# Causal attention: value products of two key blocks in a row, and the projections of finished chunks moved

**Trace summary.** How to read it: one execution, slowest core, us unless ns; L and a number is a source line. 1 busy time by engine, 2 the same in 40 slices (tenths; PEclk the granted TensorE clock), 3 DMA queues, 4 the chain that set the end, 5 groups by cost and what they waited for, 6 DMA issues and landing times. The chain is left out here.

```text
span 1795.2 us, 25021 instructions
## 1 busy us (share of the span) xinstructions
PE 1626.7 (91%) x8797; PEld 881.4 (49%) x8849; DVE 983.2 (55%) x2214; ACT 818.3 (46%) x1338; POOL 354.4 (20%) x492
## 2 busy tenths in 40 slices
PE   7889977999997997999699989998799987979998
PEld 2436653344433664446444555666333344545665
DVE  7663447887772334535553353446633447963444
ACT  5643333566665332433143333222688856743221
POOL 1314232222222523201330032001300100032000
PEclk9989987999998998999899989998899988989999
DMA  4642025010103201000000016553211024105544
GB/s 111 233 131 90 25 74 152 28 55 28 55 2 129 105 30 40 1 1 1 1 0 1 0 32 132 122 124 86 81 48 34 17 52 124 55 31 125 119 112 94
DMA packets 56221, 120.22 MB, mean 67 GB/s; under 512 B 8439, under 2 KB 35095, under 8 KB 51299
## 3 DMA queue, kind: packets, MB, share of 16 engines
q1 hardware_dynamic: 53628, 113.55, 23.3%
q0 software_dynamic: 2432, 5.00, 0.8%
q10 hardware_dynamic: 39, 0.07, 0.0%
HBM read 85.38 MB, written 19.96 MB: 59 GB/s over the span
## 5 line engine op out<-in xcount | busy, mean ns | idle before, releaser
L2471 DVE TENSOR_REDUCE a_most<-psum 128x1 f32<-128x512 f32 (+3 forms) x304 | 181.7, 655 | 31.0 <-PE psum L2317 20.3
L2429 ACT ACTIVATE a_probs<-psum 128x512 f32<-128x512 f32 (+1 forms) x304 | 155.4, 578 | 94.8 <-PE psum L2347 62.6
L3302 ACT ACTIVATE t_silu<-psum 128x512 f32<-128x512 f32 x136 | 81.2, 597 | 240.6 <-PE psum L3360 239.5
L3377 PEld LDWEIGHTS psum<-t_slot,t_hid 128*128 128x128 f32 x1024 | 132.1, 192 | 55.9 <-issue 49.7
L2730 ACT ACTIVATE ga_probs<-psum 128x1024 f32<-128x1024 f32 (+2 forms) x160 | 138.5, 951 | 24.3 <-PE psum L2644 24.2
L3473 DVE TENSOR_TENSOR t_prod<-t_silu,psum 128x512 f32<-128x512 f32 x104 | 71.5, 688 | 137.4 <-ACT t_silu L3302 137.4
L3377 PE MATMUL psum<-t_slot,t_hid 128*128 128x128 f32 x1024 | 134.4, 277 | 3.0 <-DVE t_hid L3464 3.0
L3360 PE MATMUL psum<-xnT,t_slot 128*128 128x512 f32 x256 | 131.2, 594 | 3.1 <-ACT t_silu L3302 3.1
L3365 PE MATMUL psum<-xnT,t_slot 128*128 128x512 f32 x256 | 130.7, 592 | 0.0
L2314 PE MATMUL psum<-a_ks,a_qs 96*128 96x512 bf16 (+3 forms) x384 | 119.7, 342 | 10.5 <-DMA a_qs<-a_most_parts 3.8
L3464 DVE TENSOR_TENSOR t_hid<-t_prod,t_spread 128x512 f32<-128x512 f32 x128 | 89.9, 705 | 37.5 <-DMA t_spread<-factors 31.0
(11 more groups left out here) (453 smaller groups left out, 3007.9 us busy)
## 6 DMA issues: line engine op xcount, KB each, us to landing
t_spread<-factors SPq DMA_DIRECT2D x64, 512.0 KB, 6.4
m_experts<-experts_dram SPq DMA_DIRECT2D x14, 768.0 KB, 9.1
c_halves<-xnT SPq DMA_DIRECT2D x48, 128.0 KB, 2.3
t_slot<-experts_dram SPq DMA_DIRECT2D x32, 192.0 KB, 5.2
a_qs<-scratch_q SPq DMA_DIRECT2D x16, 288.0 KB
a_ks<-scratch_k SPq DMA_DIRECT2D x24, 192.0 KB
ga_qs<-scratch_q SPq DMA_DIRECT2D x16, 288.0 KB
la_qs<-scratch_q SPq DMA_DIRECT2D x16, 288.0 KB
```

The costliest lines, as they stand in the source:

```text
L2429: act.activation(probs[:, (n * BLOCKS + b) % PROBS, h0:h0 + heads, 0:wide], src, ACT.Exp, scale=SCALE).then_inc(probs_ready, 1)
L2471: v.tensor_reduce(most[:, row, h0:h0 + heads, qt % KPH], src, AX.X, ALU.max).then_inc(max_read, 1)
L3377: ins = pe.matmul(core.psum[:, c, t * P:(t + 1) * P], left[:, t * P:(t + 1) * P], weights, start=pair < 0 and t == 0, stop=False, skip_gro ...
```

**Timings so far.**

| quantity | value |
|---|---|
| time, median of three | 1798.23 us |
| span of the profiled execution | 1795.2 us |
| TensorE busy | 1626.7 us (91%) |
| VectorE busy | 983.2 us (55%) |
| ScalarE busy | 818.3 us (46%) |
| exponentials of this stage (L2730) | 160 instructions, 138.5 us |
| value products of this stage (L2666) | 768 instructions, 82.8 us |
| score products of this stage (L2644) | 361 instructions recorded, 77.4 us |

**Reference program.**

```python
def global_latent_attn(x, wq, w_kv_down, w_k_up, w_v_up, wo):
    q = split_heads(x @ wq, H)
    latent = x @ w_kv_down
    k = split_heads(latent @ w_k_up, KVH)
    v = split_heads(latent @ w_v_up, KVH)
    q, k = (rope(q, BASE_G), rope(k, BASE_G))
    q, k = (qk_norm(q), qk_norm(k))
    k, v = (repeat_kv(k), repeat_kv(v))
    i = jnp.arange(x.shape[1])
    causal = i[:, None] >= i[None, :]
    return merge_heads(sdpa(q, k, v, causal)) @ wo

def sdpa(q, k, v, mask):
    scores = jnp.einsum('bhqd,bhkd->bhqk', q, k) / np.sqrt(HD).astype(np.float32)
    scores = jnp.where(mask, scores, jnp.float32(-1e+30))
    probs = jax.nn.softmax(scores, axis=-1)
    return jnp.einsum('bhqk,bhkd->bhqd', probs, v)
```

**Modification.** Before, the value products of block b - 2 follow the scores of every block b. After, they follow every second block: behind the scores of block b (odd) come the value products of blocks b - 3 and b - 2, and they now stand behind the turns and projections of that block instead of ahead of them. Chunks 0, 1 and 2 are turned for projection at block 9 of groups 4, 5 and 7 in the bank of the first half; before, chunk 0 was turned at block 4 of group 4 in the bank of the second half, and chunk 1 at block 9 of group 4.

```diff
-    PROJECT = {(GPB, KPH): (0, 1), (GPB, 2 * KPH + 1): (1, 0), (GROUPS - 1, 2 * KPH + 1): (2, 0)}
+    PROJECT = {(n, 2 * KPH + 1): (c, 0) for c, n in enumerate((GPB, GPB + 1, GROUPS - 1))}
...
                 if n and kt == 0:
                     pe.wait_ge(o_ready, 2 * (n - 1) + half + 1)
-                if kt == 0 and (n, half) == (GPB, 1):
-                    pe.wait_ge(y_added, 1)
-                if kt == 0 and (n, half) == (GPB + 1, 0):
-                    pe.wait_ge(y_added, 2)
+                if kt == 0 and half == 0 and n in (GPB + 1, GPB + 2):
+                    pe.wait_ge(y_added, n - GPB)
...
                     for u in range(first_unit[b], first_unit[b + 1]):
                         scores(n, u)
-                    if b >= LAG:
-                        values(n, b - LAG)
-                    elif n:
-                        values(n - 1, BLOCKS - LAG + b)
                     if b == TURN_A:
                         turn(n, 0)
                     if b == TURN_B and n:
...
                     if (n, b - 1) in PROJECT:
                         c, half = PROJECT[n, b - 1]
                         project(c, O_BANK[half])
+                    if b % LAG == LAG - 1:
+                        for k in range(b - LAG - 1, b - 1):
+                            if k >= 0:
+                                values(n, k)
+                            elif n:
+                                values(n - 1, BLOCKS + k)
```

**Effect.** New time over old: 1.0095, so slower.

| | before | after |
|---|---|---|
| time, median | 1797.67 us | 1817.45 us (1810.91 to 1819.38) |
| ratio | 1 | 1.0095, interval 1.0075 to 1.0115 |
| span of the profiled execution | 1795.2 us | 1817.6 us |
| one group of the stage (third) | 20.06 us | 22.40 us |
| the stage, first clearing of the value slots to the last root | 172.97 us | 191.11 us |

The change made the kernel slower by 1.0%, where 0.5% faster was forecast. The spans of the two profiled executions differ by 22.4 us, of which the stage accounts for 18.1. The profiled execution after reached the stage 3.9 us later than the one before, through code that is the same in both. It ran longer than the median, and those 3.9 us are left out of the account.

A forecast was written before the change was run, and what follows sets the result against it. The matrix engine was taken to set the pace; 12 us of saved mode changes, cut by scalar-engine starving to 1.1 us per group or 9 us in all, gave 1789.5 us, range 1785.5 to 1795.

The forecast's parts named there:

- a transpose in between: Where a transpose comes between products, the scalar engine was expected to starve; no separate size was given.
- TensorE sets the pace: In the stage's eight head groups, the matrix engine, busy 20.58 of 21 us, was taken as the limit.
- fewer changes of array mode: Six pairs of changes between score and value products fewer per group: 1.5 us, 12 us in eight groups.
- The size of one change of array mode: Start to start, 0.14 us lost from values to scores and 0.11 from scores to values.
- the sum over a group: Per head group, six pairs of changes at 0.25 us each were to save 1.5 us.
- ScalarE's remaining idle: Scalar engine idle per group: 2 us left instead of 3.3, a group of about 19.1 us, saving 1.1.
- The overlap at a pair: At full-width blocks, two value blocks (1.7 us) fit within scores three units ahead (about 2.8 us), just feeding both engines.
- The warned-of way to slower: Pairs starve the scalar engine at half of six pairs, masks late: group 0.8 us longer, about 1804.5 us; slower given 0.06.
- the moved projections are neutral: Same three projections in banks free by then: at most half a microsecond gained where one leaves the fifth group.

**Why the prediction was wrong.**

The main cause of the measured slowdown (1817.45 against 1797.67 us) is a wait of TensorE. At block 3 of each group but the first, the turn (the transpose on TensorE) of the previous group's second half now stands ahead of both value blocks, which run as a pair. It waits for a copy of VectorE that comes late, and TensorE idles 1.59 us with the value products it could have run standing behind it. With the copy made earlier and TensorE's order untouched, the wait fell to 0.19 us, the group from 22.40 to 21.00 us (20.06 before the change) and the kernel to 1808.0 us. Over the whole stage TensorE's wait for the copy adds up to 12.4 us after the change, in eight turns, of which the last (0.8 us) waited before the change as well; with the copy made earlier it was 2.1 us. That leaves some 11.6 of the stage's 18.1 us to this wait. With the turn moved one block later and all pairs kept, it took 1801.9 us. With the pairs put back ahead of the turns it took 1808.6 us.

**The order of a block was read as harmless.** This is the step that failed: the prediction worked from the lengths of products and never asked what the turn waits for. It named a transpose in between as a place where ScalarE starves, with no wait of TensorE and no price of its own. The profile before had the answer: VectorE's copy of the finished half started 1.87 us after TensorE had ended the half's last value product (1356.11 against 1354.24, when GpSimd, which waits for that product, went on). It stood behind a mask that waits for block 1's exponentials, and a full value block of 1.07 us, the scores of block 3 and a second value block filled that time. Single value blocks put behind the turns, without any pair, already cost 7.6 us (1804.8 us). There the wait was 0.61 us, as one value block still ran ahead of it.

**That TensorE sets the pace was wrong for the widest blocks.** The forecast credited 12 us to fewer changes of array mode and took losses off it, which needs TensorE to be the limit, as its busy share of 98% suggests. But in blocks 4 to 7 ScalarE makes eight exponentials in 7.44 us without a gap, before and after, and in every kernel tried it ran through these blocks without one. 0.93 us a unit is its own pace. TensorE's saved time went into waits. The chief ones of one group, first before, then after:

```profile
PEld psum L2644 <- ACT ga_probs L2730: 4.6, 8, 0.8
...
ACT ga_probs L2730 <- PE psum L2644: 2.8, 5, 1.3
```

```profile
PEld psum L2644 <- ACT ga_probs L2730: 6.1, 8, 0.8
ACT ga_probs L2730 <- PE psum L2644: 5.4, 4, 2.9
...
PE psum L2644 <- ACT ga_probs L2730: 1.8, 5, 0.4
...
PE psum L2672 <- DVE ga_o L2754: 1.6, 1, 1.6
```

(Total, times and longest wait in us.) The weight loads for the scores waited 4.6 us for ScalarE before and 6.1 after, while ScalarE in its turn went from 2.8 to 5.4 us of waiting for scores: each engine waits for the other at another block. TensorE's matmuls, for which the view before has no wait in that group, now stand idle for 3.4 us of it: 1.8 us for ScalarE and 1.6 for the copy. The Trainium skill (Perfetto Trace Analysis, Identifying the Most-Contended Engine) says that the matmul busy share is not a good measure of how close TensorE is to roofline. The traces agree: in the kernel with value pairs and both turns in blocks without a pair, TensorE was busy 0.96 us less per group (18.68 against 19.64), and the group was only 0.13 us shorter (19.93 against 20.06).

**The size of one change of array mode was right, the sum over a group was not.** Two value blocks in a row take 1.86 us from start to the next scores (1353.92 to 1355.78), against two times 1.00 before: 0.14 us less, as forecast. Two narrow score blocks, of 256 and 128 columns, took 0.87 us to their next value products before and 0.77 us in a row after, against a forecast of 0.11 us less. But the six pairs of changes in a group, forecast at 0.25 each or 1.5 us, lowered TensorE's busy time by only 0.61 us, and by 0.96 with both turns apart from the pairs. In the wide blocks TensorE now waits for ScalarE between scores. The Trainium skill (TensorEngine Tiling (Array Packing), Key Properties) says that a change of tiling mode drains the engine. The trace is in line with it, with 0.14 us lost from values to scores.

**ScalarE's remaining idle was forecast at 2 us per group and measured at 5.4.** The starting point was too high as well: 3.3 us were scaled from a neighbouring stretch, while the groups of 20.06 and 20.24 us themselves had 2.8 and 3.1 (ScalarE busy 17.24 and 17.15 us). Of the difference to before, 1.6 us is the gap ahead of block 4 (2.90 against 1.28), and 0.7 us the gap ahead of block 8 (0.84 against 0.15).

**The overlap at a pair left out the scores on both sides of it.** The prediction set 1.7 us of a pair against 2.8 us of exponentials and found both engines just fed. But TensorE can start the last unit's scores only when ScalarE has freed their place, and from then on three units, 2.8 us, are all that ScalarE has, the first of them begun some 0.1 us before. Ahead of block 8, those scores (0.44 us), the turn (0.53), the pair (1.86) and the next scores up to ScalarE's restart (0.70) took 3.53 us, from 1352.95 to 1356.48, and the gap was 0.84 us. With both turns in blocks that have no pair the same way took 3.10 us, from 1342.20 to 1345.30, and the gap was 0.40 us: a pair alone already outlasts the exponentials in hand. The group was 19.93 us, 0.13 less than before. By this, an estimate of 1 us in eight groups is all that pairs bring in steady groups here, where 9 were forecast.

**The warned-of way to slower had the right kind and the wrong culprit.** It named ScalarE starved by pairs, 0.8 us per group and 1804.5 us. Starved it was, but a group grew by 2.34 us, and mostly through a turn that waits. Its own terms, three pairs at 1 us less 1.5 us of saved changes, give 1.5 us and more per group and not 0.8. The pairs by themselves cost nothing in the steady groups (19.93 us with both turns apart from them, 20.06 before).

**That the moved projections are neutral was right.** The kernel before with that move alone took 1797.7 us against 1797.2 for the kernel before, ratio 1.0002.

**One loss was not looked at: the first group.** From the clearing of the value slots to the third group's value copy it took 25.23 us before and 27.76 after; it was about as long, 27.3 us, in the kernel with both turns apart, and ate the gain there. Nothing precedes it that could fill TensorE, and the first value products now stand behind block 3's scores instead of block 2's. Traces in which the clock came back sooner separate this in part. The kernel with only the second half's turn moved one block later has the same order in its first group as the changed kernel, and its mean granted clock there was 0.93 in place of 0.82: the first group took 26.11 us. With single value blocks ahead of the turns and the projections moved alone it took 24.97 us, also at 0.93. So the order costs about 1.1 us at the same clock, and the other 1.6 us went with the longer time at the lower clock. Each is one execution.

The account of the stage: 2.5 us in the first group, 2.4 us each in the next three (67.50 against 60.35 us), 4.6 in the two with projections and 3.9 to the end, 18.1 in all.

**What to carry to other kernels.**

TensorE ran its products in the program's order here and paid for one late operand with everything behind it, so before moving work past an instruction, find what that instruction waits for and what used to run in the wait. A busy share near 100% of TensorE does not show that it is the limit; look for stretches in which another engine runs without a gap, since savings elsewhere were worth nothing there in this case. When work is batched to save switches, check that the batch and whatever stands next to it, the producer's own steps before and behind it included, fit into what the consumer has in hand, here three units or 2.8 us against 3.1 with a pair and 3.5 with a pair and a turn.

**What was not expected of the hardware.**

TensorE's granted clock stood at 0.50, the lower level of 1.2 GHz, for a time in the first microseconds of the stage, and how long differed between traces. Stretches of 2 us (length, busy times, then the granted clock), first before, then after:

```profile
1294.90:1296.90 2.00, 2.00 (x16) 0.55 (x12) 1.38 (x2) 1.80 (x3) 0.00 (x0) 0.50 0.46 116
1296.90:1298.90 2.00, 2.00 (x21) 0.48 (x13) 0.69 (x2) 0.92 (x2) 0.00 (x0) 0.99 0.67 225
```

```profile
1296.80:1298.80 2.00, 1.27 (x7) 0.67 (x8) 0.69 (x1) 2.00 (x4) 0.00 (x0) 0.50 0.24 81
...
1300.80:1302.80 2.00, 2.00 (x14) 0.47 (x7) 0.64 (x2) 0.00 (x0) 0.00 (x0) 0.50 0.71 207
1302.80:1304.80 2.00, 2.00 (x8) 0.61 (x6) 0.00 (x0) 1.41 (x2) 0.00 (x0) 0.64 0.77 182
```

Before, the stage starts at 1288.90 us and the clock is back at 1.00 some 8 us later. After, it starts at 1292.84, and the clock takes some 11 us. TensorE was busy 1.27 us of the stretch from 1296.80, where before it had value products to run; at the lower level the first two value blocks, 512 and 384 columns, took 3.21 us, against 1.71 for the same pair at full clock. Of five traces of kernels with value pairs four showed some 11 us. The fifth, with the second half's turn alone at block 4, showed some 4 us, as did the kernel before with the projections moved alone. In these two the clock was already low in the first 2 us (0.56 and 0.50 against 0.75 to 0.80 in the others). The kernel before itself and the one with single value blocks behind the turns showed 8. So the long stretch goes with the pairs in four of five, but the executions also differ among themselves, and it is not shown that the pairs cause it.

The kernel with both turns apart from the pairs had ten times from 1795.35 to 1802.76 us in two clusters, four of 1795.4 to 1798.2 and six of 1801.1 to 1802.8. Over the whole execution the mean granted clock was 0.949 to 0.950 in the four and 0.944 to 0.949 in the six, so a longer time at the lower clock may be part of the difference. Which clock the stage's start had in each is open, as only one of the ten left a trace.
